# A message-passing graph layer: SP's loop program without bounds checks, half of its q-row transfers on ScalarE's queue

## The diff under test

SP's program for the main loop was a hardware loop over four groups at a time; it is now written out for all 196 groups, with constant loop numbers. The first nodes of the tiles are read into registers for two groups at once and without the run-time check of their bounds. SP brings the q rows of tiles 0 and 1 of each group. Those of tiles 2 and 3 are brought by ScalarE's queue: ScalarE reads the two nodes and issues the two transfers for group g + 4 behind its two activations of the loop body, and those of the first four groups ahead of the loop. TensorE waits for both.

```diff
+        q_by_act = [sem(f"q_by_act{k}") for k in range(4)]
...
-                def fast(i):
-                    for j in range(BODY):
-                        g = num(i, j)
-                        if j % 2 == 0:
-                            wait(sp, hot_lin, g - 2)
-                            sp.dma_start(xs[0:KX, j // 2, :], x_stack[:, bass.ds(g * GROUP, 2 * GROUP)]).then_inc(
-                                x_main[j // 2], 16)
-                        wait(sp, pre_summed, g - 3)
+                for g in range(NG):
+                    i, j = at(0, g)
+                    if g % 2 == 0:
+                        wait(sp, hot_lin, g - 2)
+                        sp.dma_start(xs[0:KX, j // 2, :], x_stack[:, g * GROUP:(g + 2) * GROUP]).then_inc(
+                            x_main[j // 2], 16)
                         _, at_node = nc.values_load_multi_w_load_instructions(
-                            bases[0:1, bass.ds(g * TPG + NG, TPG)], [mybir.EngineType.SP], min_val=0, max_val=N - 1)
-                        for t in range(tiles(i, j)):
-                            sp.dma_start(w3q[M1:M1 + TWIN, j, t, :], q_table[bass.ds(at_node[t], TWIN), :]).then_inc(
-                                q_in[j], 16)
-                    load_res(i)
-                passes(sp, fast)
+                            bases[0:1, NG + g * TPG:NG + (g + 2) * TPG], [mybir.EngineType.SP], min_val=0,
+                            max_val=N - 1,
+                            skip_runtime_bounds_check_because="a node of an edge, below N by the kind of input")
+                    wait(sp, pre_summed, g - 3)
+                    for t in range(2):
+                        sp.dma_start(w3q[M1:M1 + TWIN, j, t, :],
+                                     q_table[bass.ds(at_node[g % 2 * TPG + t], TWIN), :]).then_inc(q_in[j], 16)
+                    if j == BODY - 1:
+                        load_res(i)
...
+                def load_q(i, j):
+                    i, j = at(i, j)
+                    if not exists(i, j):
+                        return
+                    g = num(i, j)
+                    wait(act, pre_summed, g - 3)
+                    _, at_node = nc.values_load_multi_w_load_instructions(
+                        bases[0:1, bass.ds(g * TPG + NG + 2, 2)], [mybir.EngineType.Activation], min_val=0, max_val=N - 1,
+                        skip_runtime_bounds_check_because="a node of an edge, below N by the kind of input")
+                    for t in range(2, TPG):
+                        act.dma_start(w3q[M1:M1 + TWIN, j, t, :],
+                                      q_table[bass.ds(at_node[t - 2], TWIN), :]).then_inc(q_by_act[j], 16)
+
+                act.wait_ge(q_stored, 16 * NQ)
+                for g in range(BODY):
+                    load_q(0, g)
                 keep_edges(0, 0)
                 keep_edges(0, 1)
                 keep_messages(0, 0)
...
                         keep_edges(i, j + 2)
                         keep_messages(i, j + 1)
+                        load_q(i, j + BODY)
...
-                    pe.wait_ge(q_in[j], i * (16 * TPG) + 16 * n)
+                    pe.wait_ge(q_in[j], i * 32 + 32)
+                    pe.wait_ge(q_by_act[j], i * 32 + 32)
```

## What the kernel has to compute

```python
N, E, C = 6250, 100000, 96          # nodes, edges, channels; 4 numbers per edge
def _mlp(h, W, b, gamma, beta):     # linear, ReLU, batch norm over all rows
    h = relu(h @ W + b)
    mu, var = mean(h, 0), mean((h - mu) ** 2, 0)
    return gamma * (h - mu) * rsqrt(var + 1e-5) + beta

h = relu(layernorm(x))
node_feat = _mlp(h, W_node, ...)
edge_feat = _mlp(edge_attr, W_edge, ...)
message = _mlp(concat([h[src], h[dst], edge_feat], 1), W_msg, ...)
out = x + segment_sum(message, dst, N) + node_feat      # dst is sorted
```

## Baseline

| | us |
|---|---|
| median of three runs | 1119.44 |
| the profiled execution's own time | 1120.07 |
| its span in the trace | 1118.3 |
| PE busy | 781.5 (70%) |
| PE weight loads busy | 635.8 (57%) |
| VectorE busy | 544.2 (49%) |
| ScalarE busy | 369.7 (33%) |
| GpSimd busy | 750.8 (67%) |

### One profiled run, no edit

The page is one execution under the profiler, slowest core; times in us unless marked ns, Lnnn a source line. Parts: engine busy times, 40 slices in busy tenths (PEclk is TensorE's granted clock), DMA queues, the critical chain, the costliest instruction groups (busy, mean ns, idle before and its releaser), DMA issues.

```text
span 1118.3 us, 22745 instructions
## 1 busy us (share of the span) xinstructions
PE 781.5 (70%) x4800; PEld 635.8 (57%) x4800; DVE 544.2 (49%) x1401; ACT 369.7 (33%) x620; POOL 750.8 (67%) x786
## 2 busy tenths in 40 slices
PE   3416966626777767776777777767788777777778
PEld 3315722215666656665666666656677665666664
DVE  8778799983333333333334334333343333334335
ACT  4614988842222222222222222222222222222220
POOL 6877777777777777777777777777777777730000
PEclk9758988876899898889889889898887889889899
DMA  9655333352222222222222222222232222221113
GB/s 286 212 190 127 92 87 86 87 141 59 63 62 61 61 64 61 61 62 63 62 60 63 62 61 61 62 62 62 61 63 62 61 61 64 62 43 22 25 21 89
DMA packets 93984, 87.01 MB, mean 78 GB/s; under 512 B 65445, under 2 KB 70069, under 8 KB 93832
## 3 DMA queue, kind: packets, MB, share of 16 engines
q0 software_dynamic: 25024, 38.49, 16.1%
q1 hardware_dynamic: 68352, 47.05, 15.8%
q10 hardware_dynamic: 584, 1.22, 0.3%
HBM read 68.80 MB, written 14.54 MB: 75 GB/s over the span
## 4 chain that ended last, share of the span: by engine, by line
SPq 54%; issue 21%; DVE 10%; PE 7%; ACT 5%; DMA 3%; ACTq 0%; DVEq 0%
SPq L438 28%; SPq L435 20%; DVE edge_st L941 4%; SPq L431 3%; ACT r_sb L577 3%; SPq L416 2%; PE pc L670 2%; DMA big_a<-zeros 1%; DMA xs<-x_stack 1%; PE pa L695 1%; PE pc L762 1%; PE pd L773 1%; DVE ln_buf L856 1%; DVE ring L877 1%; SPq L273 1%
## 5 line engine op out<-in xcount | busy, mean ns | idle before, releaser
L466 POOL DMA_INDIRECT ring<-p_table,src_idx x734 | 693.5, 945 | 223.8 <-issue 197.6
L773 PE MATMUL pd<-hm 128*97 128x193 f32 x1564 | 341.4, 368 | 0.0
L773 PEld LDWEIGHTS pd<-hm 128*97 128x97 f32 x1564 | 281.0, 191 | 9.8
L762 PE MATMUL pc<-w3q,r_sb 128*128 128x96 f32 x1564 | 245.7, 307 | 13.9 <-DMA w3q<-q_table 7.7
L762 PEld LDWEIGHTS pc<-w3q,r_sb 128*128 128x128 f32 x1564 | 218.2, 216 | 20.3 <-issue 9.7
L741 PE MATMUL pa<-xs,we_stack 128*128 128x512 bf16 x196 | 83.4, 426 | 204.3 <-DMA xs<-x_stack 204.1
L615 ACT ACTIVATE r_sb<-pa 128x512 f32<-128x512 f32 x196 | 116.8, 596 | 326.6 <-PE pa L741 323.8
L1004 DVE TENSOR_SCALAR hm<-pb 128x384 f32<-128x384 f32 x196 | 109.1, 557 | 222.6 <-PE pb L747 195.5
L625 ACT ACTIVATE hm<-pc 128x384 f32<-128x384 f32 x196 | 96.3, 491 | 312.2 <-DVE pc L1015 304.2
L1015 DVE TENSOR_TENSOR pc<-pc,ring 128x384 f32<-128x384 f32 x196 | 110.8, 565 | 97.9 <-PE pc L762 91.5
L741 PEld LDWEIGHTS pa<-xs,we_stack 128*128 128x128 bf16 x196 | 20.6, 105 | 235.2 <-issue 219.8
(11 more groups left out here) (112 smaller groups left out, 360.9 us busy)
## 6 DMA issues: line engine op xcount, KB each, us to landing
w3q<-q_table SPq DMA_DIRECT2D x782, 11.2 KB
ring<-p_table,src_idx POOLq DMA_INDIRECT x734
xs<-x_stack SPq DMA_DIRECT2D x98, 72.0 KB
x_stack<-ring SPq DMA_DIRECT2D x6, 980.0 KB, 7.5
xs<-x_stack SPq DMA_DIRECT2D x98, 60.0 KB
ring<-in_x_nodes SPq DMA_DIRECT2D x5, 480.0 KB, 8.8
big_a<-zeros SPq DMA_DIRECT2D x1, 2400.0 KB, 13.4
p_table<-ring SPq DMA_DIRECT2D x12, 192.0 KB
```

What stands on the lines that cost most here:

```text
L466: nc.gpsimd.indirect_dma_start(out=ring[:, tile * C:(tile + 1) * C], out_offset=None, in_=table, in_offset=bass.IndirectOffsetOnAxis(ap=id ...
L762: last = nc.tensor.matmul(pc[:, j % 2, t * C:(t + 1) * C], r_sb[:, j % 2, t * TILE:(t + 1) * TILE], w3q[:, j, t, :], start=True, stop=True)
L773: last = nc.tensor.matmul(pd[0:M1, j % 2, 0:HW], hm[:, j, t, WIN:HW], hm[:, j, t, :], start=(t == 0), stop=(t == n - 1))
```

## Measured

New time over old: 0.9099, so faster.

| | before | after |
|---|---|---|
| median, us | 1119.99 (4 runs, 1118.36 to 1120.57) | 1018.92 (4 runs, 1017.40 to 1020.31) |
| ratio, 95% interval | 1 | 0.9099 (0.9080 to 0.9119) |
| the profiled execution's own time, us | 1120.07 | 1020.13 |
| its span, us | 1118.3 | 1018.4 |
| last addition of gathered rows, us | 1095.59 | 996.17 |

The change takes off 101 us, 9.0%. Of the 99.9 us by which the span is shorter, 99.4 lie before the last addition of gathered rows. The page of the kernel after: its share of the span by engine, the slices of 25.5 us each, and the chain that ended last by engine and by line.

What follows compares the result with a forecast made beforehand. SP was taken to bound the loop, GpSimd's gathers its end after the change: 993 us, 2 of landing, about 6 of additions, near 1002; with the 22.7 us tail, span about 1025, time 1027 us, between 1020 and 1048.

Steps and rivals of the forecast that it cites:

- Main cause of the gain: Main loop: SP paces it at 4.29 us a group; with SP well under 3 us, GpSimd's gathers set the end.
- GpSimd's finish near 993 us: Gathers: 81 per 100 us, 4.98 us a group, without regard to the loop; the last 35 end near 993 us.
- What comes after that finish: Loop end: 2 us of landing, then three groups' additions, about 6 us; last addition near 1002 us instead of 1095.59.
- the tail: Behind the last addition of gathered rows: its 22.7 us stays, making the span about 1025 us.
- The catch-up: Main loop: at 3 us a group it catches GpSimd after about 120 groups, near 620 us, then follows it.
- The 2.92 us: Main loop: time between additions where `xs` and `w3q` are there, so other engines could go at about 3 us a group.
- ScalarE: no obstacle: Main loop: ScalarE keeps up at about 2.9 us a group; strongest no-gain way was its reaching 4.4, time 1142 us.
- TensorE's clock: Kernel's end: a lower TensorE clock while it waits could cost some microseconds.
- A later forecast: SP's program written out, checks kept: SP stays near 4.1 us a group, about 1085 us (1070 to 1110).

## Review

### Why the prediction was right in the main cause and missed its range

The forecast was 1027 us, between 1020 and 1048; the measured median is 1018.92, 1.1 us under the lower bound. The step that failed is what was to follow GpSimd's last gather.

**Main cause of the gain: right.** The forecast was that SP paced the loop and that GpSimd would set the end after the change. The loop was paced by SP, 54% of the chain that ended last, at 4.29 us a group; the change took SP off that chain, and GpSimd's gathers, which go their own pace, now set the end. The pace asked for is small: the loop's first addition is at 263.5 us and the last addition falls 2.4 us behind the last gather's end at 993.8, so 195 groups have (996.2 - 263.5) / 195 = 3.76 us each. Whatever is under that gives the whole gain, and whatever is above it does not:

| kernel | us a group, before any wait for gathers | last addition, us | time, us |
|---|---|---|---|
| before | 4.29 | 1095.59 | 1119.99 |
| SP written out, checks kept, all four transfers | 3.85 | 1015.33 | 1040.33 |
| ScalarE's share of the transfers alone | 2.94 | 995.08 | 1017.85 |
| SP written out, unchecked, all four transfers | 2.88 | 994.25 | 1019.16 |
| the change | 2.63 | 996.17 | 1018.92 |
| the change, half of the later gathers left out | 2.63 | 778.12 | 802.63 |

Either part of the change alone brings all of it, so their gains do not add. That GpSimd is the new bound is shown by the last row, where cutting its work takes 216 us off the changed kernel, while the same cut left the kernel before at 1121.04 us (one run each). With that bound out of the way the change would be worth 317 us; GpSimd keeps two thirds of that.

**GpSimd's finish near 993 us, at its pace of before: right.** The last gather ends at 993.79 us, before the change at 992.59; 80 or 81 gathers came in each 100 us of the loop, whatever else the loop did.

**What comes after that finish: the step that failed.** The prediction said "After 993 us come 2 us of landing, then the last three groups, whose additions take about 6 us", and had the last addition near 1002 us. Measured is 996.17. It took the program's order, in which a group is reported once the gathers of three more are issued, for the order in time. The landing is right: 2.4 us from the last gather's end to the addition. The three waiting groups were not there: the group before the last was added at 992.89 us, before the gathers had ended, and from the last gather's end on only the last group was left. GpSimd's sequencer, which reads its program, runs eleven or twelve gathers ahead of the one under way, so the reports of three groups back (twelve gathers) were not late. With each report held back by six groups instead of three the time was 1018.09 us, no different. There the additions did lag their gathers by 15.3 us in mid-loop, about three groups, yet the sequencer was free of its last gather 15 us before that gather was done, and the loop worked the lag off, seven additions in 17 us.

In numbers: the terms 993, 2 and 6 add up to 1001, and were written as 1002. The forecast span, 1025, is 6.6 us over the measured 1018.4. Of these 5.6 are the wait behind the last gather (8 forecast, 2.4 measured), 1.0 the slip in the sum, 0.5 the tail (22.7, measured 22.2) and 0.3 rounding; GpSimd's end, 0.8 later than forecast, goes the other way. The median lies 1.2 us below the profiled execution's own time.

The Trainium skill, Perfetto Trace Analysis, section DMA Instruction — SWDGE (GPSIMD), says that such an instruction moves on to the execution FIFO of each of the processors that write its descriptors, that the sequencer is ready for the next instruction before that, and that its shown end is the end of writing descriptors, not of the transfer. The trace agrees: the report behind the addition at 983.15 us came ahead of eight gathers that stand before it in the program, and 2.4 us lie between the last shown end and the addition.

**The range: too narrow below.** It allowed 21 us for a slower end and 7 for a faster one, although 6 us of the sum, the three groups behind GpSimd's finish, rested on the program's order and on no row.

**The catch-up: right in kind, wrong in size, without effect on the time.** Forecast were 3 us a group and a bend near 620 us, measured 2.63 and 540. The 2.92 us was taken between two additions of the kernel before, as a place where all inputs were there. It was not quite: TensorE's weight load for the second group still waited 0.23 us for `w3q`.

```profile
379.86 0.97 PEld L762 LDWEIGHTS pc<-w3q,r_sb 128*128 128x128 f32 x8 [0.23 <-DMA w3q<-q_table]
```

With everything there TensorE is busy 100% and goes at 2.63.

**ScalarE: no obstacle.** It was put at 2.9 us a group, though the terms given, 1.09 and 1.6 us, make 2.7. It keeps up with 2.63: two issues together show as 1.06 us, beside 1.09 us of activations, and in the first phase it waits for TensorE's `pc` products 84.7 us in 150. The Trainium skill, DMA: Bandwidth & Descriptors, section Issuing engines are not separate DMA queues, says that issuing from several engines saves the sequencer's time and nothing else. The runs agree: moving half of the transfers took SP's own issues and reads off the pace (4.29 to 2.94 us a group), and where SP had already been relieved by the program written out without the checks it took nothing more off the time (1019.16 us without ScalarE's share, 1018.92 with it).

**TensorE's clock: no cost seen.** A lower clock was said to cost perhaps some microseconds at the end. It was granted 1.00 of full speed, the 2.4 GHz level, while TensorE was busy without gaps, and 0.86 to 0.90 once it waited for gathers, when it had time to spare; the tail behind the last addition took 22.2 us, no longer than before.

**SP's cost: the checks more than the loop.** Of SP's 4.29 us a group, the checks of four reads were 1.0 (eight reads: 2.80 us with, 0.78 without) and the hardware loop with its smaller reads 0.42. The prediction had not split them. A later forecast, that the program written out with the checks kept would save 0.2 us a group and take 1085 us, missed: it saved 0.42 and took 1040.33 us.

### What to carry to other kernels

When an engine that paces a loop is relieved, the gain ends at the next engine's own finish: work out the pace that this finish asks of the loop, here 3.76 us a group, and do the cheapest thing that gets below it. Here writing SP's program out without the checks, or moving half the transfers, was enough by itself (leaving out the checks in the hardware loop as it was has not been tried; from 4.27 and 1.01 us, 3.26 us a group is the estimate), and further time in the loop lies with GpSimd's gathers. At the end of such a stage, take the order in time from rows, not from the order of the program: where a sequencer hands on a dozen gathers ahead, a report that stands behind them in the program can come before they have run.

### What was not expected of the hardware

GpSimd's sequencer went eleven or twelve gathers (some 15 us at 1.25 us each) ahead of the gather under way. With a report placed behind the gathers of six more groups, the additions lagged their own gathers by 15.3 us in every group from 166 to 188, while eleven of the gathers ahead of the report had not begun. In the changed kernel the report of the group added at 983.15 us stands in the program behind a gather that began at 992.84.

The bounds check of one address read took SP 0.25 us, (2.80 - 0.78) / 8, while eight unchecked reads together took 0.78 us. The profile of one execution is behind each of these figures; how deep the queue is, and whether its depth depends on the transfer, was not tried.
